# The product with V of a fused scan and attention kernel, as four 32x32 tiles per group

### What is the reference?

```python
def step(h, z_t):                                  # 32 steps, one after the other
    gate = sigmoid(h @ Wh.T + z_t @ Wz.T + b)
    return tanh(h * (1 - alpha) + gate * z_t)
x = x + hs                                         # hs: the h of every step
Q2, K2 = x @ Wq2 + bq2, x @ Wk2 + bk2
V = concat(cond, x) @ Wv + bv
A = softmax(Q2 @ K2.T * s) - alpha1 * softmax(Q1 @ K1.T * s)   # per batch element, 32x32
x = x + A @ V
```

### What does the change do?

The tile `aT_diag`, its memset by GpSimd and ScalarE's sixteen copies to its diagonal go. Each group's product with V is four matmuls of 32 rows by 32 weight columns, whose weights are the turned blocks where VectorE's transpose left them; each reads 32 partitions and writes the same 32 partitions of one PSUM bank. VectorE's transpose releases TensorE directly. Output part 1 moves from ScalarE to VectorE, part 2 the other way.

```diff
-    OUT_BY_ACT = (0, 1, 4, 6, 8)
+    OUT_BY_ACT = (0, 2, 4, 6, 8)
...
-        aT_diag = sb("aT_diag", [P, G, P])
...
-            pool.memset(aT_diag[:, :, :], 0.0).then_inc(zeroed, 1)
...
-            def place(c):
-
-                act.wait_ge(aT_turned, c + 1)
-                g = slice(c * GC, (c + 1) * GC)
-                for i in range(GI):
-                    r = slice(i * T, (i + 1) * T)
-                    last = act.activation(aT_diag[r, g, r], aT_sb[r, g, :], ACT.Copy)
-                last.then_inc(aT_ready, 1)
-
-            act.wait_ge(zeroed, 1)
-            for c in range(3):
+            for c in range(NCH):
                 exp(c)
-            for c in range(NCH):
-                place(c)
-                if c + 3 < NCH:
-                    exp(c + 3)
-                if c >= 1 and c - 1 in OUT_BY_ACT:
-                    keep_out(c - 1)
-            for n in range(NCH - 1, len(OUT_PARTS)):
+            for n in range(len(OUT_PARTS)):
                 if n in OUT_BY_ACT:
                     keep_out(n)
...
-                dve.transpose(rows(aT_sb, c), rows(a_sb, c)).then_inc(aT_turned, 1)
+                dve.transpose(rows(aT_sb, c), rows(a_sb, c)).then_inc(aT_ready, 1)
...
-                    last = pe.matmul(ps_o[n][:, (g - first) * D:(g - first + 1) * D], aT_diag[:, g, :], v_rows[:, g, :],
-                                     start=False, stop=True, skip_group_check=True)
+                    for i in range(GI):
+                        r = slice(i * T, (i + 1) * T)
+                        last = pe.matmul(ps_o[n][r, (g - first) * D:(g - first + 1) * D], aT_sb[r, g, :],
+                                         v_rows[r, g, :], start=False, stop=True, skip_group_check=True)
```

More of the change, by code:

```diff
@@ L163, in build_gated_scan_then_diff_attention @@
         ld_x = [sem(f"ld_x{n}") for n in range(RING)]
-        ident_made, ones_made, b_split, leak_made, ld_leak, bk_made, zeroed = (
-            sem(n) for n in ("ident_made", "ones_made", "b_split", "leak_made", "ld_leak", "bk_made", "zeroed"))
+        ident_made, ones_made, b_split, leak_made, ld_leak, bk_made = (
+            sem(n) for n in ("ident_made", "ones_made", "b_split", "leak_made", "ld_leak", "bk_made"))
         w_turned, wT_ready, c_turned, condT_ready = (
@@ L180, in build_gated_scan_then_diff_attention @@
                              "w_made", "w_spread", "w_ready", "masks"))
-        s_done, max_ready, dif_ready, e_ready, sum_ready, inv_ready, p_ready, a_ready, aT_turned, aT_ready = (
+        s_done, max_ready, dif_ready, e_ready, sum_ready, inv_ready, p_ready, a_ready, aT_ready = (
             sem(n) for n in ("s_done", "max_ready", "dif_ready", "e_ready", "sum_ready", "inv_ready",
-                             "p_ready", "a_ready", "aT_turned", "aT_ready"))
+                             "p_ready", "a_ready", "aT_ready"))
         o_done, stored, v_stored = (sem(n) for n in ("o_done", "stored", "v_stored"))
```

### What does the profiler show before the change?

The page is one execution under the profiler, slowest core; times in us unless marked ns, Lnnn a source line. Parts: engine busy times, 40 slices in busy tenths (PEclk is TensorE's granted clock), DMA queues, the critical chain, the costliest instruction groups (busy, mean ns, idle before and its releaser), DMA issues.

```text
span 88.8 us, 2895 instructions
## 1 busy us (share of the span) xinstructions
PE 79.7 (90%) x827; PEld 72.9 (82%) x827; DVE 63.4 (71%) x277; ACT 62.6 (70%) x236; POOL 36.1 (41%) x80
## 2 busy tenths in 40 slices
PE   6998599999999999999999999999999379999900
PEld 2475499999999999999999999999899269988800
DVE  0498655688878798887878888889988849762400
ACT  4231324698899998899898999989981309999510
POOL 6992222346535455545444454554620022410000
PEclk9999755799999999999999999999999999999998
DMA  1571310202105105105104114400303028998996
GB/s 26 161 196 30 98 21 0 59 5 62 51 15 177 49 14 177 42 17 177 31 28 167 38 31 142 153 0 0 121 5 104 21 83 253 311 292 221 282 288 177
DMA packets 15899, 9.17 MB, mean 103 GB/s; under 512 B 1665, under 2 KB 14978, under 8 KB 15890
## 3 DMA queue, kind: packets, MB, share of 16 engines
q1 hardware_dynamic: 15650, 8.85, 34.4%
q0 software_dynamic: 96, 0.07, 0.5%
q10 hardware_dynamic: 144, 0.13, 0.5%
HBM read 4.85 MB, written 4.19 MB: 102 GB/s over the span
## 4 chain that ended last, share of the span: by engine, by line
PE 70%; ACT 10%; DVE 8%; issue 3%; DMA 2%; SPq 0%
PE bank L644 29%; PE bank L632 18%; PE bank L613 9%; ACT aT_diag L394 7%; DVE b_parts L415 4%; PE bank L606 4%; DMA b_row<-in_L_cond_b_dram 2%; PE bank L738 2%; PE bank L756 2%; PE bank L623 2%; ACT out_sb L386 2%; PE bank L590 1%; ACT e_sb L382 1%; PE bank L746 1%; PE bank L709 0%
## 5 line engine op out<-in xcount | busy, mean ns | idle before, releaser
L632 PE MATMUL bank<-hT,WhT 128*128 128x64 f32 x124 | 25.5, 289 | 1.5 <-ACT hT L326 1.5
L291 POOL TENSOR_TENSOR x1T<-zT,hT 128x128 f32<-128x128 f32 x31 | 14.2, 457 | 26.4 <-ACT hT L326 25.1
L632 PEld LDWEIGHTS bank<-hT,WhT 128*128 128x128 f32 x124 | 19.9, 202 | 3.3 <-ACT hT L326 2.0
L446 DVE SCALAR_TENSOR_TENSOR gz<-bank,zT 128x64 f32<-128x64 f32 x64 | 14.3, 224 | 9.8 <-ACT bank L321 9.1
L321 ACT ACTIVATE bank<-bank 128x64 f32<-128x64 f32 x64 | 14.2, 222 | 6.6 <-PE bank L632 5.5
L326 ACT ACTIVATE hT<-bank 128x64 f32<-128x64 f32 x64 | 14.3, 223 | 4.1 <-DVE bank L451 2.3
L441 DVE TENSOR_TENSOR leak_h<-hT,leak_tile 128x64 f32<-128x64 f32 x62 | 16.9, 272 | 0.0
L451 DVE TENSOR_TENSOR bank<-leak_h,gz 128x64 f32<-128x64 f32 x64 | 14.7, 229 | 1.1
L282 POOL COPY x_all<-x1T 128x128 f32 (+1 forms) x32 | 13.2, 412 | 5.1 <-POOL x1T L291 3.7
L332 ACT ACTIVATE q_all<-bank,cols 128x128 f32 (+1 forms) x32 | 15.1, 480 | 0.0
L340 ACT ACTIVATE k_all<-bank,cols 128x128 f32 (+1 forms) x29 | 14.1, 485 | 1.2 <-PE bank L644 0.4
(11 more groups left out here) (85 smaller groups left out, 103.7 us busy)
## 6 DMA issues: line engine op xcount, KB each, us to landing
v_rows<-v_scratch SPq DMA_DIRECT2D x8, 256.0 KB, 5.4
x_nat<-in_x_dram SPq DMA_DIRECT2D x28, 64.0 KB, 1.9
v_scratch<-v_nat SPq DMA_DIRECT2D x7, 256.0 KB, 2.1
out_dram<-out_sb SPq DMA_DIRECT2D x7, 256.0 KB, 3.4
x_nat<-in_x_dram SPq DMA_DIRECT2D x2, 128.0 KB, 2.6
out_dram<-out_sb SPq DMA_DIRECT2D x2, 128.0 KB, 2.9
v_scratch<-v_nat SPq DMA_DIRECT2D x1, 192.0 KB, 1.9
W_sb<-in_L_cond_W_dram ACTq DMA_DIRECT2D x1, 128.0 KB, 2.7
```

Source lines behind the costliest of these rows:

```text
L291: pool.tensor_tensor(x1T[:, u, :], zT[:, u, :], hT[:, u, :], ALU.add).then_inc(x1_ready, 1)
L446: dve.scalar_tensor_tensor(out=half(gz, c), in0=ps_th[c], scalar=1.0, in1=half(zT[:, u, :], c), op0=ALU.add, op1=ALU.mult).then_inc(gz_rea ...
L632: pe.matmul(of_step(ps_u[c], u), WhT[:, :], half(last, c), start=False, stop=True, skip_group_check=True).then_inc(u_ready[c], 1)
```

### What were the times without the change?

| | before |
|---|---|
| median of 3 runs (lowest, highest) | 90.19 us (89.95, 90.64) |
| profiled execution, its own time | 90.91 us |
| its span | 88.8 us |
| mean granted TensorE clock | 0.959 of full speed |
| PE busy | 79.7 us (90%), 827 matmul instructions |
| DVE, ACT, POOL busy | 63.4, 62.6, 36.1 us |
| chain that ended last: PE, ACT, DVE | 70%, 10%, 8% of the span |
| in that chain: placing on the diagonal (ACT L394) | 7% |
| in that chain: first piece of the bias split (DVE L415) | 4% |
| read from and written to HBM | 4.85 MB, 4.19 MB |

### What happened to the run time?

Change in run time: -4.7%.

The kernel takes 86.68 us (median of 10 executions, 85.41 to 89.9), where the kernel before took 90.29 us on the same chips (89.95 to 90.88). Disturbed, slower executions are left out of the comparison, six of the twelve of the kernel after, and the ratio is 0.9525, 95% interval 0.9478 to 0.9572: 4.3 us less, where the plain difference of the medians is 3.6 us. The profiled execution took 86.29 us, its span is 84.2 us and its mean granted clock 0.990; before it was 88.8 us and 0.959.

The account below looks back on a forecast made before the run. The prediction took the wait for VectorE's cast to bound the start and a nearly full TensorE the end. It summed 90.2 - 1.9 (start) - 0.3 (placing) + 0.6 (product) = 88.6 us, range 87.0 to 94.0.

Parts of the forecast that it names:

- the memset holds VectorE up: At the start: GpSimd's 3.53 us memset holds up VectorE's 3.82 us cast, which should take some 0.2 us without it.
- 1.9 us at the start: First gate product: starts at 9.18 us; without the memset, the tanh ends the wait instead, saving 9.18 less 7.24.
- which the scan passes on to the end: From start through scan: the 1.9 us saved at the first gate product reaches the kernel's end as 1.9 us.
- the placing: At the end: removing ScalarE's copies to the diagonal brings 0.3 us at most, as TensorE is nearly full there.
- 0.6 us for the product in tiles: Product with V: eight overlapping tile instructions take 0.24 to 0.3 us per group, adding 0 to 2 us, likeliest 0.6.
- The rival: Product with V: tiles overlap only in pairs, 0.48 us per group, 7.7 us more, 95 us; slower by over 1%: 0.27.

### Why was the prediction right in its direction and wrong in its size?

The main cause of the measured outcome, 4.3 us or 4.7% less (3.6 us by the medians), is GpSimd's 3.53 us memset of the diagonal tile, which the change removes: with the memset alone put back, the new kernel took 0.9973 of the old one's time, and the old kernel with only its memset cut up and moved took 0.9598, against 0.9525 for the whole change. The memset cost time twice: it held up VectorE's first cast and with it the scan's start, 1.8 us, and the wait that this made on TensorE was followed by a fall of its clock, some 2 us more. The prediction was 88.6 us, at the lowest 87.0, and 86.68 us was measured.

**Right: the memset holds VectorE up.** The prediction read a cast of 128 numbers that took 3.82 us and ended with a memset of another tile, on another engine, as held up by it. Half a memset gave a cast of 2.10 us, none a cast of 0.21 us; each long cast ended 0.08 us behind the memset. The Trainium skill, in "Advanced Engine Details and Errata", section Mode Summary, says that VectorE's second SBUF port is shared with GpSimd and that VectorE's instructions in a two-port mode and those of GpSimd block each other. The three lengths of the cast agree with that; no run here shows the port itself.

**Right as far as it went: 1.9 us at the start.** It was worked out as the start of VectorE's first gate product, 9.18 us, less 7.24, the end of the tanh that it would wait for instead. With the memset moved and all else as before, the first gate product starts at 7.37 us: 1.8 us.

**The step that failed: "which the scan passes on to the end" stood for all that the start would bring.** The late state also left TensorE idle, 0.49 us busy in the two from 8 to 10 us, and behind that its granted clock was at half for about seven microseconds. From 10 to 17 us it got 33 matmul instructions done, and 54 in the same kernel with the idle gap filled. The page before shows the fall, in its rows of TensorE's busy share and granted clock over 40 slices:

```profile
PE   6998599999999999999999999999999379999900
PEclk9999755799999999999999999999999999999998
```

The clock falls to 7 and 5 tenths in slices 5 to 8, right behind the idle time that the prediction was about to remove. The sum had no term for it. Its size by the traces is 2.0 us: with the memset moved the scores, the first products behind the scan, start 67.10 - 63.28 = 3.8 us earlier, and 1.8 of that is the gate product. Six matmuls that compute nothing, put into the gap of the old kernel with its memset in place, kept the clock up, brought the scores 2.5 us forward and the time to 0.9829, which is 1.5 us with an interval of 0.3 to 2.8: that the clock has a price is shown, its size only roughly. So 1.8 + 2.0 = 3.8 us, where 3.6 us were measured for the memset moved alone. In the prediction's own sum, with nothing for the end, it gives 90.2 - 1.8 - 2.0 = 86.4 us, close to the measured 86.68.

**A further 0.9 us of the traces is chance, or at least not shown to be the change's.** In the profiled execution of the new kernel the gate product starts at 6.43 and not at 7.37 us, because TensorE did its first work faster. Timeline of the same bf16 matmul of 512 columns, in the new kernel, in the old one with its memset moved, and in the old one at a granted clock of 0.50:

```profile
3.97 0.43 PE L571 MATMUL bank<-const-bfloat16-1.0 128*128 128x512 bf16 x1
...
3.90 0.63 PE L592 MATMUL bank<-const-bfloat16-1.0 128*128 128x512 bf16 x1
...
10.46 0.63 PE L590 MATMUL bank<-const-bfloat16-1.0 128*128 128x512 bf16 x1
```

Near 4 us it took 0.63 us in the old kernel too, 0.64 us with the memset put back and 0.63 us with half a memset. So 0.63 us looks like the lower clock, and the new kernel's trace like one in which the clock rose sooner, though the row of granted clock shows 1.00 there in every kernel. One trace can't tell whether this comes with the change; but with the memset put back it took 0.43 us at 5.12 us, and in the old kernel 0.63 us at 4.92 us, so the moment varies where the memset is the same.

**Right in kind: the placing was worth little; 0.3 us was forecast and none seen.** ScalarE's copies to the diagonal had 7% of the chain of waits, but TensorE was nearly full beside them. The new kernel has none, and needs 21.8 us from the scores to the end, against 21.7. With the memset put back, the tiles and the missing copies together brought 0.0027 of 90.0, 0.2 us, with an interval from 0.3 us lost to 0.8 gained. In the profiled execution of the new kernel TensorE had a gap of 0.60 us without a recorded cause in the product, so the 0.3 us may be hidden there. With the memset put back there was no such gap, and it took 21.6 us.

**Mis-sized: 0.6 us for the product in tiles.** How far the small tiles overlap was estimated from the scores as 2.5 and set somewhat higher, so that a group of 128 rows takes 0.24 to 0.3 us. Measured, 96 tile instructions took 2.82 us and the 24 full ones 2.86 us, 0.24 us per group: eight tile instructions cost what two full ones do, the lower end of the forecast, and the term is zero. The rival, that the tiles overlap only in pairs, with 0.48 us per group and 95 us in all (a time outside the prediction's own range, which ended at 94.0), is out: each tile instruction costs 29 ns (2.82/96), a quarter of the full one's 119 ns (2.86/24). The scores' 12 ns for an instruction of 32 columns, against a quarter of 119, was a poor measure of this: it is another shape, over a short stretch, with the latency of a matmul in it.

So the mechanism at the start was right, and so was the judgement that the end is worth little; the miss is the clock's 2 us and the 0.6 us.

### What carries over to other kernels?

Where an engine's wait is removed, look at TensorE's granted clock right behind that wait: if the wait made TensorE idle and the clock fell, the fall belongs to the price of the wait, and here it doubled it. A large memset on GpSimd isn't free because GpSimd is idle: a tiny copy on VectorE at the same time can last as long as the memset, so look for another place for it. Here eight pieces in the scan held nothing up that was seen. An operation that has 7% of the chain of waits can be worth nothing that is measurable, when the next engine is full beside it.

### What did the runs show of the hardware?

- The cast was held though it had started before the memset's recorded start: at 3.31 against 3.60 us, and it lasted to 7.21; recorded times of GpSimd are rough. In the scan the moved pieces of 128x512 held nothing up in that way. Timeline of VectorE in the kernel with its memset moved,

```profile
10.20 0.23 DVE L453 TENSOR_TENSOR bank<-leak_h,gz 128x64 f32<-128x64 f32 x1
10.34 0.22 DVE L443 TENSOR_TENSOR leak_h<-hT,leak_tile 128x64 f32<-128x64 f32 x1
```

and GpSimd's row of the same time:

```profile
10.11 0.57 POOL L294 MEMSET aT_diag<- 128x512 f32 x1
```

An addition and a product took 0.23 and 0.22 us, their usual time, beside a memset that ran from 10.11 to 10.68 us. VectorE has no cast there, so whether the kind of instruction or the size of the memset makes the difference wasn't tried.
- Four 32x32 tiles on the diagonal, with different rows of the array, write four quarters of the same PSUM bank at the speed of one full matmul, in float32 (two instructions each). The Trainium skill, in "TensorEngine Tiling (Array Packing)", section Gotcha 1: PSUM Pressure, says that different row tiles cannot access the same PSUM bank at the same time. By that the four tiles of a group would run one after another, some 0.95 us as an estimate (eight instructions at the 119 ns of a full one), and the traces say otherwise: 2.82 us for twelve groups against 2.86 us.
- Going between tiles and full matmuls has a price. Between the first product and the next, two instructions of the residual stand; from its start to the next product's it is 72.22 - 71.85 = 0.37 us with tiles, and 76.84 - 76.62 = 0.22 us with the full-size product before. The same Trainium skill page, section Key Properties, says that a change of tiling mode drains TensorE. These rows agree, as far as a longer step shows it, with 0.15 us; with the memset put back the step is 76.45 - 76.08 = 0.37 us again.
- The clock can fall in the scores too: with half a memset and with the memset moved, TensorE waited some 1.6 to 1.9 us without a recorded cause there, as in every kernel here, and in these two traces the clock fell to 0.50 from 68 to 70 us. The twenty instructions there that transpose the residual took 2.72 and 3.16 us, and 2.40 us in the kernels before and after, whose clock stayed up. Why it fell in these two and not in the other four wasn't tried.
